# A Mamba-2 layer with a gated MLP: xs made before L times G, and the chunk-state recurrence in scalar-tensor-tensor steps between the convolution taps

**Profile.** One profiled execution on the slowest core, in us unless ns is written; L12 is line 12 of the kernel. 1 busy time (PEld: TensorE's weight loads), 2 busy tenths in 40 slices (PEclk: granted clock), 3 DMA queues, 4 the chain that ended last, 5 costly groups with the idle time before them and its releaser, 6 DMA issues.

```text
span 1940.0 us, 33260 instructions
## 1 busy us (share of the span) xinstructions
PE 1792.6 (92%) x10359; PEld 1486.4 (77%) x10359; DVE 1506.6 (78%) x1505; ACT 1150.4 (59%) x2125; POOL 786.9 (41%) x696
## 2 busy tenths in 40 slices
PE   5998999899998999899989999999989998699998
PEld 4777787778877787778777877778777877578877
DVE  7888868887887868886898688886888688884444
ACT  2687737773777547773878377654777377632221
POOL 1365215541555135531664155513553165333310
PEclk8999999999999999999999999999999999899999
DMA  4334214330434033411433043403342143302210
GB/s 143 120 122 122 66 44 132 111 114 5 133 100 143 19 91 107 137 65 43 130 113 114 5 134 112 132 16 92 115 128 65 44 136 108 96 11 72 77 32 38
DMA packets 68294, 173.98 MB, mean 90 GB/s; under 512 B 9168, under 2 KB 20720, under 8 KB 60080
## 3 DMA queue, kind: packets, MB, share of 16 engines
q1 hardware_dynamic: 68272, 173.69, 29.7%
HBM read 171.04 MB, written 2.62 MB: 90 GB/s over the span
## 4 chain that ended last, share of the span: by engine, by line
PE 38%; issue 22%; DVE 15%; ACT 10%; DMA 7%; POOL 6%; DVEq 1%; SPq 1%; ACTq 1%; POOLq 0%
DMA e<-acum_scr 7%; ACT L L769 4%; PE pd L538 4%; PE pd L540 4%; PE pd L539 4%; DVE u L989 3%; PE px L439 3%; PE px L441 3%; PE px L440 3%; POOL yt L1402 3%; PE pz L439 3%; PE pz L440 3%; PE pz L441 3%; PE pw L504 2%; DVE ysum L1097 2%
## 5 line engine op out<-in xcount | busy, mean ns | idle before, releaser
L1023 DVE TENSOR_TENSOR L<-L,G 128x1024 f32<-128x1024 f32 x128 | 272.3, 2166 | 117.9 <-ACT L L781 117.9
L769 ACT ACTIVATE L<-Ab,a_col 128x128 f32<-128x128 f32 x1024 | 306.4, 390 | 13.1 <-POOL a_col L1389 8.8
L989 DVE SCALAR_TENSOR_TENSOR u<-px,convx,u 128x1022 f32<-128x1022 f32 (+2 forms) x216 | 275.3, 1274 | 19.1 <-DVE u L989 9.9
L439 PE MATMUL pz<-hT_hi,wz_hi 128*128 128x512 f32 (+1 forms) x664 | 274.2, 413 | 0.9 <-DVE u L989 0.9
L439 PE MATMUL px<-hT_hi,wx_hi 128*128 128x512 f32 (+1 forms) x664 | 267.8, 403 | 0.9 <-DVE u L989 0.8
L441 PE MATMUL pz<-hT_hi,wz_lo 128*128 128x512 f32 (+1 forms) x664 | 261.4, 394 | 0.0
L441 PE MATMUL px<-hT_hi,wx_lo 128*128 128x512 f32 (+1 forms) x664 | 261.3, 393 | 0.0
L440 PE MATMUL pz<-hT_lo,wz_hi 128*128 128x512 f32 (+1 forms) x664 | 260.2, 392 | 0.0
L440 PE MATMUL px<-hT_lo,wx_hi 128*128 128x512 f32 (+1 forms) x664 | 259.9, 391 | 0.0
L1379 POOL TENSOR_TENSOR wz_lo<-wz_raw,wz_hi 128x512 fp32r<-128x512 f32 x73 | 116.2, 1592 | 258.4 <-ACT wz_hi L730 258.4
L538 PE MATMUL pd<-wo_hi,y_hi 128*128 128x512 f32 x512 | 204.5, 399 | 2.1 <-DVE y_lo L1085 2.1
(11 more groups left out here) (167 smaller groups left out, 3798.6 us busy)
## 6 DMA issues: line engine op xcount, KB each, us to landing
Ab<-acum_scr SPq DMA_DIRECT2D x64, 1024.0 KB, 8.5
e<-acum_scr SPq DMA_DIRECT2D x128, 256.0 KB, 7.3
wx_raw<-in_wpair SPq DMA_DIRECT2D x73, 256.0 KB, 3.0
wz_raw<-in_wpair SPq DMA_DIRECT2D x73, 256.0 KB, 3.1
wo_raw<-in_wo SPq DMA_DIRECT2D x64, 256.0 KB, 2.6
wx_raw<-in_w1T SPq DMA_DIRECT2D x10, 256.0 KB, 2.9
wz_raw<-in_w3T SPq DMA_DIRECT2D x10, 256.0 KB, 2.9
wo_raw<-in_w2T SPq DMA_DIRECT2D x10, 256.0 KB, 2.9
```

Of the source, the lines that this page charges most:

```text
L439: e.matmul(ps[0:rows, b, :], w_hi[:, k, 0:rows], hT_hi[:, k, t], start=(k == 0), stop=False)
L769: a = e.activation(L[:, h, c, :], Ab[:, h, c * P:(c + 1) * P], ACT.Relu, bias=a_col[:, c, h:h + 1], scale=-1.0)
L989: e.scalar_tensor_tensor(u3[:, :, back:LEN], ps[:, :, 0:LEN - back], w(TAPS - 1 - back), u3[:, :, back:LEN], ALU.mult, ALU.add).then_inc(s ...
L1023: e.tensor_tensor(L[:, h, :, :], L[:, h, :, :], G[:, :, :], ALU.mult).then_inc(gl_ok, 1)
```

**Timings so far.**

| what | value |
|---|---|
| time, median of 3 runs | 1940.79 us (1933.47 to 1950.07) |
| span of the profiled execution | 1940.0 us |
| TensorE matmul busy | 1792.6 us (92%) |
| VectorE busy | 1506.6 us (78%) |
| ScalarE busy | 1150.4 us (59%) |
| GpSimd busy | 786.9 us (41%) |
| one tap after the first (L989), mean | 1274 ns |
| L times G (L1023), 128 instructions | 272.3 us, mean 2166 ns |
| L exponent (L769), 1024 instructions | 306.4 us, mean 390 ns |

**Reference program.**

```python
zxbcdt = hidden_states @ in_proj_w.T
gate, xBC, dt = ...                          # split
xBC = silu(causal_conv(xBC, conv_w) + conv_b)  # 4 taps
x, B, C = ...
dt = softplus(dt + dt_bias);  A = -exp(A_log)
xs = x * dt
A_cumsum = cumsum(A * dt within a chunk)
L = exp(segment_sum(A * dt))                 # lower triangle
Gm = einsum('bcihn,bcjhn->bhcij', C, B)
Y_diag = einsum('bhcij,bcjhd->bcihd', Gm * L, xs)
decay_states = exp(A_cumsum[..., -1:] - A_cumsum)
states = einsum('bckhn,bhck,bckhd->bchdn', B, decay_states, xs)
S[c] = exp(A_cumsum[c, -1]) * S[c - 1] + states[c]   # the recurrence over chunks
Y_off = einsum('bckhn,bchdn,bhck->bckhd', C, S before the chunk, exp(A_cumsum))
y = (Y_diag + Y_off + D * x) * silu(gate)
y = grouped_rms_norm(y) * norm_w
out = layernorm(hidden_states + y @ out_proj_w.T)    # then the MLP and a second layernorm
```

**Change tried.** VectorE makes xs ahead of L times G instead of behind it. The third tap moves behind the recurrence. The recurrence is no longer five whole-width operations (four multiplies or adds and one copy, 256 elements each) but eight scalar-tensor-tensor instructions of 64 elements, one for each chunk (2), sequence (2) and head (2), that multiply and add at once. ScalarE makes the copy of the first state, behind the exponential of `e2` and ahead of tanh of x, and VectorE's recurrence waits for it. (In the very last tile xs came first already.)

```diff
             def off(n):
-                e.wait_ge(rec, done(5 * (n + 1)))
+                e.wait_ge(s0_ok, done(n + 1))
+                e.wait_ge(rec, done(2 * (n + 1)))
...
+            def first_state(n):                       # ScalarE
+
+                e.wait_ge(pe_st, done(n + 1))
+                e.wait_ge(pe_off, done(n))
+                e.activation(S[:, :, 0, :], pw_st[:, :, 0, :], ACT.Copy).then_inc(s0_ok, 1)
...
                     skip(n - 1, m - 1)
                     wo_split(n - 1, j - 1)
                     decay_start(n - 1)
+                    first_state(n - 1)
                     tanh_x(m, n, g + 1)
...
             def recur(n):                             # VectorE
                 e.wait_ge(pe_st, done(n + 1))
                 e.wait_ge(pe_off, done(n))
                 e.wait_ge(dec_ok, done(n + 1))
-                decayed(1, pw_st[:, :, 0, :])
-                e.tensor_copy(S[:, :, 0, :], pw_st[:, :, 0, :]).then_inc(rec, 1)
-                e.wait_ge(rec, done(5 * n + 1))
-                e.tensor_tensor(S[:, :, 1, :], S[:, :, 1, :], pw_st[:, :, 1, :], ALU.add).then_inc(rec, 1)
-                e.wait_ge(rec, done(5 * n + 3))
-                decayed(2, S[:, :, 1, :])
-                e.wait_ge(rec, done(5 * n + 4))
-                e.tensor_tensor(S[:, :, 2, :], S[:, :, 2, :], pw_st[:, :, 2, :], ALU.add).then_inc(rec, 1)
+                e.wait_ge(s0_ok, done(n + 1))
+                for c in range(1, NST):
+                    if c > 1:
+                        e.wait_ge(rec, done(2 * n + c - 1))
+                    for b in range(BATCH):
+                        for h in range(HPT):
+                            d = slice(h * HD, (h + 1) * HD)
+                            i = e.scalar_tensor_tensor(S[:, b, c, d], S[:, b, c - 1, d], dec[:, b * CPB + c, h:h + 1],
+                                                       pw_st[:, b, c, d], ALU.mult, ALU.add)
+                    i.then_inc(rec, 1)
...
                 with e.Fori(1, TPG) as j:
                     m, n = m0 + 1 + j, n0 + j - 1
+                    x_dt(n)
                     times_g(n, g)
-                    x_dt(n)
-                    taps_x(m)
+                    taps_x(m, (0, 1))
                     recur(n)
+                    taps_x(m, (2,))
                     silu_x(m)
                     silu_z(n + 1, j)
                     y_carried(n)
                     y_direct(n)
```

More of the change, by code:

```diff
@@ L226, in build @@
         rec = sem("state_step")
+        s0_ok = sem("first_state_ready")
         gl_ok = sem("L_times_G_ready")
@@ L718, in _ @@
             for s in (h_hi_ok, wdt_hi_ok, wx_hi_ok, wz_hi_ok, wo_scaled, wo_hi_ok, dt_exp, a_exp, tap0, tap0c, th_x, th_c,
-                      th_z, l_relu, l_ok, dec_ok, wst_ok, e2_ok, y_skip, yhi_ok, yhi_early, ysq_ok, m_xhi, m_bhi, m_fhi, m_hi1, m_hi3, m_hi2, m_th, m_ghi):
+                      th_z, l_relu, l_ok, dec_ok, wst_ok, s0_ok, e2_ok, y_skip, yhi_ok, yhi_early, ysq_ok, m_xhi, m_bhi, m_fhi, m_hi1, m_hi3, m_hi2, m_th, m_ghi):
                 e.sem_inc(s, 1)
@@ L773, in decay_exps @@
             def decay_exps(n):
-                e.wait_ge(rec, done(5 * n))
+                e.wait_ge(rec, done(2 * n))
                 e.activation(dec[:, :, :], Ab[:, :, P - 1::P].rearrange("p h c -> p c h"), ACT.Exp).then_inc(dec_ok, 1)
@@ L1236, in group @@
                 if not last:
-                    x_dt(n)
+                    taps_x(m, (0, 1))
+                recur(n)
                 if not last:
-                    taps_x(m)
-                recur(n)
+                    taps_x(m, (2,))
                 if last:
```

**Effect.** Run time went up by 10.7%.

The changed kernel takes 2151.44 us (median of 4 runs, 2147.12 to 2152.88) against 1940.74 us before: the ratio is 1.107, with a 95% interval of 1.104 to 1.111. It is slower by 211 us.

A forecast was written before the change was run, and what follows sets the result against it. The prediction took the tile loop's ring to be bound by e2's late loads through copy, recurrence and tap: 22.3 us a pass, +168 us in 48 passes, +16 us at group ends, a little for the clock, giving 2130 us (2050 to 2200).

The forecast's parts named there:

- e2: ScalarE's decay buffer, loaded late: its exponential ends 9.6 us after L times G starts, so the recurrence waits about 3 us.
- Direction and size: Whole kernel: 2130 us expected, between 2050 and 2200; chance of slower 0.86, within 1% 0.08, faster 0.06.
- The pass of 22.3 us: Tile loop, from L times G to the next: each pass grows from a mean near 18.8 us to 22.3 us.
- The 8.6: Tanh of x to the next L times G: 9.55 us in the pass shown, less about 0.9 of TensorE waits.
- The eight narrow steps: VectorE's recurrence: eight steps of 64 elements at about 0.22 us each, some 1.8 us against 2.1 before.
- The first pass of a group: First tile pass of each group: no added wait for e2, because e2 is there already.
- The group ends: The 8 group ends: about 2 us more in each, 16 us in all.
- The forecast total: Whole kernel: 168 us more in 48 passes, 16 us at group ends, a little for the clock, giving 2130 us.
- TensorE's 87.9 us of waiting for xsd mostly go.: TensorE before the states: with xs made ahead of L times G, most of its 87.9 us wait for xsd disappears.
- xs first as a gain: VectorE: xs no longer waits behind 4.3 us of L times G, so the states come early.
- A lower TensorE clock: TensorE: longer idle stretches may bring a lower clock, for which a little time was added, no separate size given.

**Why the prediction was right, and where its terms were off.**

The main cause: in the changed kernel ScalarE makes the first state's copy behind its exponential of e2 (the decay by which the carried part is multiplied), whose two loads land late in every pass but a group's first, and the third tap and tanh of x stand behind the recurrence that waits for that copy. So each middle pass runs from the landing of e2 through exponential, copy, recurrence, tap and tanh without overlap, and the six middle passes of a group grew from 18.9 to 22.2 us. With the copy alone moved ahead of the exponential of e2 the kernel took 2021 us instead of 2151; with nothing but the e2 loads issued ahead of the 1024 KB load of Ab it took 2023 us; with the third tap alone put back ahead of the recurrence 1991 us; with copy and tap both moved, and xs first, the copy on ScalarE and the narrow steps all kept, 1948 us, 8 us above the kernel before. The parts add up to more than the whole because each of them breaks the same chain.

Point by point:

- *Direction and size.* The forecast was 2130 us with 2050 to 2200; measured 2151. The reason given, that the recurrence is tied to loads which nothing urgent had needed, is the one that the runs show.
- *The pass of 22.3 us.* It was added up from the start of L times G as 9.6 us to the end of the exponential of e2, 0.5 copy, 1.8 recurrence, 1.3 tap, 8.6 from tanh of x to the next L times G, 0.5 handovers. Measured 22.2 us in the mean. The means over the middle passes bear out the terms too: the recurrence starts 10.3 us after L times G (10.1 forecast), tanh of x 3.0 us behind it (3.1), and the next L times G 9.0 us behind that (9.1 with the handovers). The last agreement is partly luck. The 8.6 came from a pass in which that stretch took 9.55 us, less 0.9 of waits that were to go; in the mean it had taken only 8.5 us before, and it grew because L times G now stands behind xs. Single passes scatter: in the one shown after the change the same three terms are 8.8, 3.0 and 9.8 us. The middle passes cost 8 x 19.6 = 157 us, against 168 us forecast for 48 passes: the kernel before was at 18.9 us a pass and not 18.8, and the one after at 22.2 and not 22.3.
- *The eight narrow steps* were estimated at 1.8 us in all and take 1.75 us in the pass shown. They are no visible part of the loss: the kernel of 1948 us has them.
- *The first pass of a group* was taken as free of cost, because e2 is there already. It grew by 2.8 us, about 22 us over 8 groups. That step was wrong, and two parts of the change meet there. L times G, ready to run, has to stand behind xs, which waits for TensorE's turned x: with xs first alone the first pass grew by 2.1 us. And recurrence and third tap stand ahead of tanh of x whether e2 is late or not: with the copy moved ahead of e2 the first pass still took 20.2 us, with the third tap put back 18.5 us, 0.9 above before although xs stayed first. So the two do not simply add.
- *The group ends.* 2 us each were forecast, 16 us in all. Measured were 0.8 us at the last tile and 3.8 us in the stretch to the next group, 4.6 us for each of groups 1 to 7. With the copy ahead of e2 the stretch still took 67.7 us, and with the three taps first 65.0 us, against 64.4 before, which points to the tap's place for most of it. The kernel with both took 67.0 us in its profiled execution, which no theory here explains; how the stretch's 3.8 us divide stays open.
- *The forecast total.* That 2130 us came within 21 us of 2151 is in part terms that offset: the middle passes cost 11 us less than forecast, the first passes 22 us and the group ends over 2 us each more.
- *"TensorE's 87.9 us of waiting for xsd mostly go."* (xsd is xs scaled by the state decay, from which TensorE makes the states.) They did not: 105.4 us after the change. The step took it that xsd follows xs at once and at its old duration. Beside L times G a half of xsd takes 1804 ns and not 829; but that alone did not keep the wait, for with xs first alone a half took 1795 ns and the wait fell to 35.4 us, as the forecast had it. What the whole change adds is that GpSimd comes to xsd late, in the mean 1.6 us after xs ends, because its last add for the tile before is still running (in one pass xs was ready at 1036.44 and GpSimd began xsd at 1038.50, right behind that add; so it went in 50 passes). With xs first alone it was 0.4 us.
- *xs first as a gain.* With xs first alone the kernel took 1954 us, 0.6% above before (0.3 to 0.9%), and not less: its middle passes stayed as they were and its first pass grew.
- *A lower TensorE clock* was given a little. The granted clock fell from 0.985 to 0.953 in the mean. In the pass shown it was 1.00 up to the end of the stretch 1066 to 1070 and 0.75 from 1070 to 1075 us, where TensorE had sat idle for 2.71 us for the recurrence; the carried part then took 2.63 us where it takes 1.60 us in the kernel with the copy ahead of e2. The kernel before had such a spot too, at the states: behind 2.99 us of idle time for xsd they took 2.24 us in the pass shown, against 1.60 us after the change. What that costs at the end was not measured by itself; with the three taps first and the copy ahead, the clock is back at 0.985 and the time with it, so here it goes with the waits; a share of its own is not shown.

**What to carry to other kernels.**

Before a small operation is moved to an engine with time to spare, look at what stands ahead of it in that engine's program order: it inherits every wait there, and whatever waits for it inherits them too. ScalarE was busy for 59% of the time and the copy takes 0.37 us, yet behind a load that lands late it moved the kernel by 130 us. And a wait that costs little (e2 was waited for 209 us before the change as well) is a reason not to hang anything on it; a load that must be early is issued ahead of the large one whose data are needed later.

**What the runs showed of the hardware.**

- **GpSimd and VectorE slow each other.** A half of xsd on GpSimd (two SBUF inputs) took 825 to 833 ns in the kernel before, where it ran beside the taps, which have one input in PSUM and one in SBUF, and 1662 to 1831 ns after, where it ran beside L times G, two SBUF inputs. L times G suffers too. In the kernel before it took 1208 to 1225 ns with GpSimd idle (51 instructions) and 3160 to 3436 ns beside GpSimd's add into y alone (55); in the changed kernel it took 1753 ns in the mean beside xsd alone (74). The Trainium skill, page "SBUF — State Buffer", section "Who interferes with whom", has it that "a DVE instruction with two SBUF inputs contends with a GpSimd instruction that reads SBUF", through an interface that both share, and that one with at most one SBUF input, outside the 2-port modes, does not. The trace agrees with both halves of this, by the numbers above; how the two take turns it does not show.
- **A small load behind a large one lands about when the large one does.** Issued 0.5 us behind the 1024 KB of Ab, the loads of e2 took 7.4 us to land; issued ahead of it, 4.0 us. Ab itself took 8.4 us when first and 6.4 us when second. In the pass read with e2 first, Ab was issued 1.5 us behind e2, so by these medians the last byte lands about 8 us after the first issue in either order (an estimate). Putting the small loads first cost Ab next to nothing: GpSimd waited 38.7 us in total for Ab, against 35.8 us with Ab first.
